# Ten tiles of node rows fetched singly by SyncE, with the store order and the load queue changed

**Profile.** One profiled execution on the slowest core, in us unless ns is written; L12 is line 12 of the kernel. 1 busy time (PEld: TensorE's weight loads), 2 busy tenths in 40 slices (PEclk: granted clock), 3 DMA queues, 4 the chain that ended last, 5 costly groups with the idle time before them and its releaser, 6 DMA issues.

```text
span 2067.6 us, 39264 instructions
## 1 busy us (share of the span) xinstructions
PE 1583.0 (77%) x11264; PEld 1021.3 (49%) x11264; DVE 1116.0 (54%) x3224; ACT 400.7 (19%) x560; POOL 1546.2 (75%) x1581
## 2 busy tenths in 40 slices
PE   5898999999983767787777777677777767677775
PEld 3333433333331556566666655555565555455555
DVE  5756766566652454545444455554555454555556
ACT  4332333333331111111111111111111111111112
POOL 7777777777777777777777777777777777777771
PEclk8999999999997789777777798988887989988888
DMA  9999999999997111111111111111111111111111
GB/s 339 348 398 393 399 395 398 399 394 394 387 391 269 41 40 39 39 38 38 39 37 40 37 40 37 38 37 37 38 37 39 36 39 36 38 37 38 37 36 65
DMA packets 163357, 308.10 MB, mean 149 GB/s; under 512 B 38532, under 2 KB 85579, under 8 KB 162989
## 3 DMA queue, kind: packets, MB, share of 16 engines
q1 hardware_dynamic: 111969, 255.67, 31.9%
q0 software_dynamic: 50016, 51.30, 12.1%
q10 hardware_dynamic: 1338, 0.79, 0.1%
HBM read 81.84 MB, written 225.77 MB: 149 GB/s over the span
## 4 chain that ended last, share of the span: by engine, by line
POOL 61%; issue 27%; PE 4%; DVE 3%; DMA 2%; SPq 2%; ACT 0%; POOLq 0%; DVEq 0%
POOL gathered_rows L447 44%; POOL h_arena L405 18%; SPq L333 2%; DMA message_table<-y_stage 1%; PE psum L622 1%; DMA row_index<-src_cols 1%; PE psum L539 1%; PE psum L487 1%; PE psum L488 0%; PE psum L489 0%; SPq L338 0%; DMA x_direct<-h_arena 0%; DVE h_arena L797 0%; DMA gathered_rows<-message_table,row_index 0%; DVE w_lowhigh L799 0%
## 5 line engine op out<-in xcount | busy, mean ns | idle before, releaser
L447 POOL DMA_INDIRECT gathered_rows<-message_table,row_index x1043 | 1034.3, 992 | 317.9 <-issue 317.3
L502 PE MATMUL psum<-y_stage,gathered_rows 128*64 128x128 f32 x2086 | 429.8, 317 | 382.3 <-DMA gathered_rows<-message_table,row_index 345.2
L405 POOL DMA_INDIRECT h_arena<-x_rows,direct_src x520 | 503.1, 968 | 158.8 <-issue 156.9
L502 PEld LDWEIGHTS psum<-y_stage,gathered_rows 128*64 128x64 f32 x2086 | 248.3, 151 | 585.0 <-DMA gathered_rows<-message_table,row_index 483.4
L709 ACT COPY y_stage<-psum 128x512 f32<-128x512 f32 x260 | 152.2, 585 | 1200.8 <-PE psum L539 671.4
L525 PE MATMUL psum<-y_stage 128*64 128x256 f32 x2080 | 359.8, 438 | 0.8 <-DVE y_stage L931 0.8
L924 DVE TENSOR_TENSOR h_arena<-h_arena,psum 64x128 f32 x261 | 73.0, 280 | 530.9 <-PE psum L502 528.8
L487 PE MATMUL psum<-w_lowhigh,x_hl 128*128 128x512 bf16 x784 | 300.4, 383 | 68.0 <-DVE x_hl L815 30.4
L833 DVE COPY y_stage<-psum 128x1024 f32<-128x1024 f32 x196 | 239.8, 1225 | 195.7 <-DMA message_table<-y_stage 122.7
L539 PE MATMUL psum<-y_stage,w_pairs 128*64 128x64 f32 x4160 | 335.2, 254 | 0.7 <-ACT y_stage L709 0.7
L539 PEld LDWEIGHTS psum<-y_stage,w_pairs 128*64 128x64 f32 x4160 | 333.8, 169 | 1.1 <-ACT y_stage L709 1.1
(11 more groups left out here) (85 smaller groups left out, 397.9 us busy)
## 6 DMA issues: line engine op xcount, KB each, us to landing
message_table<-y_stage SPq DMA_DIRECT2D x392, 512.0 KB, 6.0
gathered_rows<-message_table,row_index POOLq DMA_INDIRECT x1043, 2.4
x_direct<-h_arena SPq DMA_DIRECT2D x104, 160.0 KB, 5.7
y_stage<-x_direct SPq DMA_DIRECT2D x260, 64.0 KB, 1.9
h_arena<-x_rows,direct_src POOLq DMA_INDIRECT x520
xT<-x2T SPq DMA_DIRECT2D x1, 6144.0 KB, 30.1
out<-y_stage SPq DMA_DIRECT2D x12, 256.0 KB, 2.0
h_arena<-basis SPq DMA_DIRECT2D x1, 2048.0 KB, 8.2
```

The costliest lines, as they stand in the source:

```text
L405: pool.indirect_dma_start(out=direct_rows[:, s, k, :], out_offset=None, in_=x_rows, in_offset=bass.IndirectOffsetOnAxis(ap=direct_src[:, t ...
L447: pool.indirect_dma_start(out=gathered_rows[0:rows, slot, :], out_offset=None, in_=table, in_offset=bass.IndirectOffsetOnAxis(ap=row_index ...
L502: last = nc.tensor.matmul(psum[0:F, q * BANK:q * BANK + width], gathered_rows[0:rows, slot, :], rhs(k, rows), start=(k == 0), stop=(k == t ...
```

**Timings so far.**

- time, median of 3 (us): 2065.4 (2064.28 to 2067.1)
- profiled execution, its own time / its span (us): 2069.36 / 2067.6
- GpSimd (POOL) busy: 1546.2 us, 75%
- TensorE (PE) busy: 1583.0 us, 77%
- VectorE (DVE) busy: 1116.0 us, 54%
- ScalarE (ACT) busy: 400.7 us, 19%
- DMA engines' busy share and traffic, 300 to 500 us: 1.02, 396 GB/s
- the same, 650 to 655 us: 0.80, 288 GB/s
- the same, 700 to 1400 us: 0.18, 38 GB/s
- chain of waits that ended last, by line: L447 44%, L405 18%, issue 27%

**Task.**

```python
W = jnp.einsum('rb,bio->rio', comp, basis)
msg = node_feats[src] * norm
s = jax.ops.segment_sum(msg, etype * N + dst, num_segments=R * N).reshape(R, N, -1)
h = jax.nn.relu(jnp.einsum('rni,rio->no', s, W) + bias)
y = h + jax.nn.relu(node_feats @ res_w.T + res_b)
y = (y - mean(y, 0)) * rsqrt(var(y, 0) + BN_EPS) * gamma + beta
return layernorm(x + y)
```

**Patch.** The last ten direct tiles leave GpSimd's list. In the second stage SyncE reads their 1280 source numbers into SBUF, loads them sixteen at a time into registers, and fetches each row of x with a transfer of its own straight into SBUF (`late_x`); TensorE waits for all of them before turn 63. From node tile 52 on, SyncE stores the rows of batch t - 1 behind the table stores of node tile t (before: batch t + 3); tiles 48 to 51 are stored with no row store between them. The loads of direct rows, but for the first turn, are issued by ScalarE.

```diff
--- before.py
+++ after.py
@@ -62,11 +62,17 @@
 DIRECT_TILES = TURNS * DIRECT_PER_TURN
 FIRST_GROUP = DIRECT_TILES // GROUP
 BATCH = 5
-BATCHES = DIRECT_TILES // BATCH
+LATE_TILES = 10
+LATE_FROM = DIRECT_TILES - LATE_TILES
+LATE_TURN = LATE_FROM // DIRECT_PER_TURN
+LATE_ROWS = 16
+BATCHES = LATE_FROM // BATCH
 RING = 6
 RING_AT = 2 * ROW
 ROWS_AT = RING_AT + RING * BATCH * F
 AHEAD = 3
+BEHIND = 1
+TURNED = NODE_TILES // 2 // RING * RING
 FIRST_COLUMNS = 2 * BATCH
 BASES_TURN = 4
 LOAD_TURN = 5
@@ -75,7 +81,7 @@
 ZERO_COLUMNS = 2048
 RES_CHUNKS = TURNS - 1
 RES_NODES = NODES_PADDED // RES_CHUNKS
-assert DIRECT_TILES % (GROUP * BATCH) == 0 and BATCHES >= NODE_TILES and RES_NODES * RES_CHUNKS == NODES_PADDED
+assert DIRECT_TILES % GROUP == 0 and LATE_FROM % BATCH == 0 and LATE_TURN == TURNS - 2 and BATCHES >= NODE_TILES and RES_NODES * RES_CHUNKS == NODES_PADDED
 assert 0 <= GROUPS - FIRST_GROUP - TURNS * QUADS < QUADS
 
 WINDOW = 128
@@ -170,6 +176,8 @@
         w_lowhigh = sb("w_lowhigh", [P, ROW], bf16)
         wide_select = w_high[:, :].bitcast(f32).rearrange("p (k n) -> p k n", k=GROUP)
         wide_iota = w_mid[:, 0:2 * WIDE].bitcast(f32)
+        late_src = w_high[0:1, :].bitcast(i32)[:, 0:LATE_TILES * P]
+        late_x = w_mid[:, :].bitcast(f32)[:, 0:LATE_TILES * F]
         stats = w_lowhigh[0:F, :].bitcast(f32)[:, 0:6 * len(CHUNKS)]
 
         w_pairs = sb("w_pairs", [P, REL_PAIRS, F], f32)
@@ -235,6 +243,8 @@
         direct_gathered = [sem(f"direct_gathered_{s}") for s in range(RING)]
         direct_stored = [sem(f"direct_stored_{s}") for s in range(RING)]
         direct_loaded = [sem(f"direct_loaded_{q}") for q in range(QUADS)]
+        s_late_src = sem("s_late_src")
+        late_fetched = [sem(f"late_fetched_{g}") for g in range(P // LATE_ROWS)]
         pair_selected = sem("pair_selected")
         pairs_summed = sem("pairs_summed")
         pairs_evacuated = sem("pairs_evacuated")
@@ -340,14 +350,23 @@
 
             for b in range(AHEAD):
                 store_direct(b, b, 0)
-            with sp.Fori(0, NODE_TILES // RING) as lap:
+            with sp.Fori(0, TURNED // RING) as lap:
                 for s in range(RING):
                     store_tile(RING // 2 * lap + s // 2, s % 2)
                     store_direct(RING * lap + s + AHEAD, (s + AHEAD) % RING, lap + (s + AHEAD) // RING)
-            for t in range(NODE_TILES // RING * RING, NODE_TILES):
+            second = TURNED + AHEAD + BEHIND
+            laps = (NODE_TILES - second) // RING
+            for t in range(TURNED, second):
                 store_tile(t // 2, t % 2)
-                store_direct(t + AHEAD, (t + AHEAD) % RING, (t + AHEAD) // RING)
-            for b in range(NODE_TILES + AHEAD, BATCHES):
+            with sp.Fori(0, laps) as lap:
+                for s in range(RING):
+                    b = second - BEHIND + s
+                    store_tile(RING // 2 * lap + (second + s) // 2, (second + s) % 2)
+                    store_direct(RING * lap + b, b % RING, lap + b // RING)
+            for t in range(second + laps * RING, NODE_TILES):
+                store_tile(t // 2, t % 2)
+                store_direct(t - BEHIND, (t - BEHIND) % RING, (t - BEHIND) // RING)
+            for b in range(NODE_TILES - BEHIND, BATCHES):
                 store_direct(b, b % RING, b // RING)
 
             table_stored(sp)
@@ -355,17 +374,23 @@
                 sp.wait_ge(direct_stored[s], 16 * len(range(s, BATCHES, RING)))
             group_span, direct_span = modes(sp)
             with sp.If((group_span < WINDOW) & (direct_span < NARROW)):
-                def load_direct(i):
-                    for q in range(QUADS):
-
-                        wait(sp, pairs_summed, QUADS * (i - 1) + q + 1)
-                        sp.dma_start(direct_x[:, q, :],
-                                     x_direct[:, bass.ds((i * DIRECT_PER_TURN + q * PAIR) * F, PAIR * F)]
-                                     ).then_inc(direct_loaded[q], 16)
-
-                load_direct(0)
-                with sp.Fori(1, TURNS) as i:
-                    load_direct(i)
+                for q in range(QUADS):
+                    sp.dma_start(direct_x[:, q, :],
+                                 x_direct[:, q * PAIR * F:(q + 1) * PAIR * F]).then_inc(direct_loaded[q], 16)
+                sp.dma_start(late_src.rearrange("o (t p) -> o t p", p=P),
+                             src_cols[:, LATE_FROM:DIRECT_TILES].rearrange("p t -> t p").unsqueeze(0),
+                             allow_slow_non_contiguous=True).then_inc(s_late_src, 16)
+                sp.wait_ge(s_late_src, 16)
+                with sp.Fori(0, LATE_TILES) as t:
+                    for g in range(P // LATE_ROWS):
+                        nodes = nc.values_load_multi_w_load_instructions(
+                            late_src[0:1, bass.ds(t * P + g * LATE_ROWS, LATE_ROWS)],
+                            engines=[mybir.EngineType.SP], min_val=0, max_val=N_NODES - 1,
+                            skip_runtime_bounds_check_because="sources are node numbers")[1]
+                        for k in range(LATE_ROWS):
+                            p = g * LATE_ROWS + k
+                            sp.dma_start(late_x[p:p + 1, bass.ds(t * F, F)],
+                                         x_rows[bass.ds(nodes[k], 1), :]).then_inc(late_fetched[g], 16)
 
             for b, (n0, m, k) in enumerate(BLOCKS):
                 sp.wait_ge(z_ready_even if b % 2 == 0 else z_ready_odd, b // 2 + 1)
@@ -515,8 +540,15 @@
 
             def sum_pair(n, i, q):
 
+                def rows(j):
+                    if isinstance(i, int) and i * DIRECT_PER_TURN + q * PAIR + j >= LATE_FROM:
+                        t = i * DIRECT_PER_TURN + q * PAIR + j - LATE_FROM
+                        return late_x[:, t * F:(t + 1) * F]
+                    return direct_x[:, q, j * F:(j + 1) * F]
+
                 pe.wait_ge(pair_selected, n + 1)
-                pe.wait_ge(direct_loaded[q], 16 * (i + 1))
+                if not isinstance(i, int) or i * DIRECT_PER_TURN + q * PAIR < LATE_FROM:
+                    pe.wait_ge(direct_loaded[q], 16 * (i + 1))
                 wait(pe, pairs_evacuated, n - 1)
                 bank = (QUADS + q % 2) * BANK
                 half = KEYS // 2
@@ -524,7 +556,7 @@
                     for parity in range(2):
                         last = nc.tensor.matmul(
                             psum[parity * F:(parity + 1) * F, bank + j * half:bank + (j + 1) * half],
-                            direct_x[:, q, j * F:(j + 1) * F],
+                            rows(j),
                             pair_select[:, q % 2, j, parity * half:(parity + 1) * half],
                             start=True, stop=True)
                 last.then_inc(pairs_summed, 1)
@@ -582,8 +614,11 @@
                                   **tail(FIRST_GROUP + n))
 
                 both(0)
-                with pe.Fori(1, TURNS - 1) as i:
+                with pe.Fori(1, LATE_TURN) as i:
                     both(i)
+                for g in range(P // LATE_ROWS):
+                    pe.wait_ge(late_fetched[g], 16 * LATE_ROWS * LATE_TILES)
+                both(LATE_TURN)
                 last_turn(TURNS - 1)
             with pe.Else():
                 with pe.Fori(1, TURNS) as i:
@@ -711,15 +746,27 @@
                         psum[:, bank:bank + BANK].rearrange("p (j r n) -> p r j n", j=PAIR, n=NARROW),
                     ).then_inc(pairs_evacuated, 1)
 
+                def load_direct(i, q):
+                    first = i * DIRECT_PER_TURN + q * PAIR
+                    tiles = min(PAIR, LATE_FROM - first) if isinstance(i, int) else PAIR
+                    act.dma_start(direct_x[:, q, 0:tiles * F],
+                                  x_direct[:, bass.ds(first * F, tiles * F)]).then_inc(direct_loaded[q], 16)
+
                 def pairs(i):
 
                     for q in range(QUADS):
                         evacuate_pair(QUADS * i + q, i, q)
+                        if not isinstance(i, int) or (i + 1) * DIRECT_PER_TURN + q * PAIR < LATE_FROM:
+                            load_direct(i + 1, q)
                         if q == 1 and not (isinstance(i, int) and i == 0):
                             evacuate_res(i)
 
+                for s in range(RING):
+                    act.wait_ge(direct_stored[s], 16 * len(range(s, BATCHES, RING)))
                 pairs(0)
-                with act.Fori(1, TURNS) as i:
+                with act.Fori(1, LATE_TURN - 1) as i:
+                    pairs(i)
+                for i in range(LATE_TURN - 1, TURNS):
                     pairs(i)
             with act.Else():
                 with act.Fori(1, TURNS) as i:
```

**Outcome.** New time over old: 0.9955, so close to no change.

The changed kernel takes 2055.84 us (2055.54 to 2057.55, five runs) beside 2065.42 us for the kernel before: 9.6 us less, a ratio of 0.9955 with a 95% interval of [0.9941, 0.9970]. Run again later among the experiments it took 2057.84 us beside 2069.28 us, ratio 0.9942 [0.9928, 0.9955]. A ratio is not the quotient of the two medians printed beside it; the two differ by up to 0.0007.

A forecast was written before the change was run, and what follows sets the result against it. The prediction took GpSimd's stream of indirect gathers as the bound: 2065.4 us, less 12.5 for ten gathers of 1.25, plus 1 for a ring stall, gives 2053.9 us, range 2051 to 2061.

The forecast's parts named there:

- the 1 us that it allowed for the ring: Near the end of the node-row gathers: GpSimd may stall for a slot freed four batches later; 1 us allowed.
- GpSimd is the bound: Whole kernel: GpSimd's 520 node-row and then 1043 table gathers set the time, 0.97 or 0.99 us each plus about 0.3.
- the joint shifts whole: From the first table gather on: the stages behind shift whole, 2065.4 - 12.5 + 1 = 2053.9 us.
- the table has to come forward for the full gain: Before the first table gather: GpSimd would arrive at 653.1 us, before the table's 654.5, so the table must come earlier, about 651.
- half of 3.3 us: Before the last table store: two batches fewer and four row stores pushed behind the table together take off 3.3 us.
- the 1280 single fetches are hidden: Second stage, SyncE: fetches take perhaps 0.5 us each, 640 us, and must end before turn 63, some 1300 us later.
- The feared crowding: Second stage: fetches make half the 1043 table gathers 0.05 us longer, 26 us, time 2080; chance of slower 0.10.
- the loads of direct rows, moved to ScalarE, are off the path: Direct-row loads issued by ScalarE: they cost no time, since that engine is busy 19%.

**Why the prediction was right, and which term was off.**

**The main cause.** GpSimd's stream of gathers sets the time, and the change shortens it by ten gathers of 1.25 us, 12.5 us; one wait on a row store, 3.7 us longer than the ordinary gap, gives part of that back. (GpSimd gathers node rows in batches of five into a ring of six slots; a slot comes free when SyncE's store of its rows, the row store, has landed. The joint is the point where GpSimd goes over to the table.) In the traces the first table gather moved from 665.57 to 656.53 us, 9.0 us earlier, and the measured time fell by 9.6 us (2065.42 to 2055.84). The forecast was 2053.9 us, 11.5 less; the direction and the range, 2051 to 2061, held. With 3.7 us in place of the 1 us that it allowed for the ring, the forecast's own sum gives 2056.6 us, 0.8 from the measured time, which is within the scatter of single runs.

**That GpSimd is the bound and that the joint shifts whole: right.** Before, GpSimd went from its last node-row gather to its first table gather with its ordinary gap of 0.30 us, and after the change too. From the first table gather to the end the profiled executions took 1402.0 us before and 1397.2 us after. Those 4.8 us cannot be put down to the change: in a second profiled execution of the changed kernel this stretch lasted 1402.0 us.

**That the store order could cost up to 1 us at a ring slot, near the end: this term was mis-sized, and misplaced.** It measured 3.7 us, and it falls at 371 us, where the order is switched, not near 650. The forecast set the landing of a row store against GpSimd's need and believed the margin to be thinnest at the end. But from the switch on SyncE needs 6.04 us for a node tile (49 tiles from 341.65 to 637.72 us) and GpSimd 6.25 us for a batch of five gathers, so the margin grows from tile to tile and is thinnest at the switch itself. There five tiles of table stores, 25.8 us, go out between two row stores, which cost GpSimd's ring all its lead; afterwards no wait of GpSimd was over 0.3 us. Four runs bear it out. The new order put alone into the kernel before made it 4.5 us slower (2073.56 against 2069.10 us), with the same wait of 3.9 us. With the row stores put one tile later in the changed kernel, so that six tiles go out between the two, the wait grew from 3.6 to 9.9 us and the time from 2057.84 to 2064.15 us. With them one tile earlier, so that it is four, the long wait vanished and the first table gather came at 653.22 us. With the order of before put back into the changed kernel it vanished as well.

**That the table has to come forward for the full gain: right, and the new order brought more than was needed.** The forecast put the table's end at 654.5 us before and at 651 after; the DMA engines stopped being full at about 654 and 649 us, while GpSimd came at 656.5. The four row stores behind the table were priced by their bytes, half of 3.3 us. The order did more: put alone into the kernel before, it let the DMA share fall to 0.34 from 648 to 650 us, where it had been 1.01, so it took some five microseconds off by itself. With the order of before SyncE had to wait for batches that were not yet gathered, and the next table stores stood behind these waits; with that order put back into the changed kernel they came to 30.6 us from 560 to 650 us, against 2.2 us with the new one. In that run GpSimd paused 2.82 us before the table and began on it at 654.16 us; the profile names no releaser, but the program has no other unmet wait there than that for the table. So the new order saves 2.5 us at the joint and costs 3.7 at the switch. By time the two cannot be told apart: 0.9942 of the kernel before with the old order, 0.9955 and 0.9942 with the new one, in three sets of runs. The gain of this change is that of the ten gathers.

**That the 1280 single fetches are hidden: right, with their length underestimated.** They were put at 0.5 us each, 640 us, and took 0.84 us each, 1070 us, to 1743.6 us. TensorE first multiplies with these rows at 1981.6 us, in the last but one turn. The feared crowding did not come: the table gathers last 987 and 992 ns in two traces of the changed kernel (992 before) and 989 ns with the 1280 transfers replaced by 80 of the same bytes. The time of that run was 0.9947 of the kernel before, between the changed kernel's 0.9942 and 0.9955.

**That the loads of direct rows, moved to ScalarE, are off the path:** the joint and the stage behind it show no loss, so the traces agree; moving the loads alone was not tried.

**What stays open.** The changed kernel gained 9.6 us in one set of runs and 11.4 in another, where the joint moved by 9.0; the intervals, worked out from those of the ratios, are 6.2 to 12.2 us and 9.3 to 14.9 us, and single runs of the changed kernel spread by 5 us there. Whether the second set holds a further 2 us that the joint does not show is not settled.

**What to carry to other kernels.**

When one engine's issue stream is the bound, each instruction moved to an idle queue is worth its spacing (issue plus gap, here 1.25 us), until the next resource, here the table's end, is reached; work out both ends before counting the gain. When the order of two streams on one queue is shifted, look at the switch, not at the steady state: for a few steps one stream gets nothing, and the ring behind it must hold that long. A test with the shift one step smaller and one step larger prices it: here the wait vanished with the one and grew by 6.3 us with the other.

**What the runs showed of the hardware that was not expected.**

- Issuing a transfer of one row of 256 bytes, its row number from a register, cost SyncE 0.53 us, one of 16 rows with the source fixed 0.33 us, one of 128 rows 0.33 us (SyncE before) or 0.34 us (ScalarE after). With its register work a fetch with a row number of its own came every 0.84 us. The one-row transfer made as many packets as the one of 16 rows, 32. Whether the row count or the register lengthens the issue was not tried.
- GpSimd's gather did not grow under a full DMA load: a gather of node rows took 967 ns at a DMA share of 1.02 in the first stage, a table gather 987 ns at about 0.2 in the second.
- The second stage, bound by 1043 equal gathers, lasted from 1397.2 to 1405.2 us in the eight profiled executions, 1397.2 and 1402.0 in two of the same kernel. Differences under 5 us between two single traces of that stage mean nothing here.
